# Second attention of a mixture-of-experts kernel: the queries' product a step ahead, elu first, values ahead of sums, routing behind

**Trace summary.** How to read it: one execution, slowest core, us unless ns; L and a number is a source line. 1 busy time by engine, 2 the same in 40 slices (tenths; PEclk the granted TensorE clock), 3 DMA queues, 4 the chain that set the end, 5 groups by cost and what they waited for, 6 DMA issues and landing times.

```text
span 956.4 us, 22441 instructions
## 1 busy us (share of the span) xinstructions
PE 848.3 (89%) x7975; PEld 756.6 (79%) x7975; DVE 698.9 (73%) x1809; ACT 575.5 (60%) x1185; POOL 624.9 (65%) x601
## 2 busy tenths in 40 slices
PE   3799999999699988986888888888899799999997
PEld 3588788888698888983666666655799799999996
DVE  7778877876467887884788987887664565668686
ACT  5755654444466656765877776754375475756562
POOL 4157767777006767584788887875777777767663
PEclk9999999999899998997999999998899899999999
DMA  9799991118278988841111111111966777799996
GB/s 265 241 407 398 398 353 48 50 61 299 88 234 247 278 274 262 268 130 57 36 41 37 38 38 39 42 42 38 332 197 215 241 247 268 246 312 336 345 348 192
DMA packets 130990, 191.06 MB, mean 200 GB/s; under 512 B 15808, under 2 KB 85952, under 8 KB 130752
## 3 DMA queue, kind: packets, MB, share of 16 engines
q1 hardware_dynamic: 96720, 141.21, 43.6%
q0 software_dynamic: 16640, 34.37, 11.2%
q10 hardware_dynamic: 17520, 14.06, 4.7%
HBM read 110.74 MB, written 80.97 MB: 200 GB/s over the span
## 4 chain that ended last, share of the span: by engine, by line
PE 54%; DVE 22%; issue 7%; ACT 6%; DMA 5%; SPq 5%; POOL 2%; DVEq 0%; ACTq 0%; POOLq 0%
PE pair L882 10%; PE pair L828 4%; PE pair L830 4%; PE pair L829 4%; PE pair L859 4%; PE pair L749 3%; PE pair L662 2%; PE pair L1016 2%; DVE a_en L1559 2%; ACT a_rows L1657 2%; DVE X L1492 2%; PE pair L669 2%; DVE stats_t L1127 2%; PE pair L963 2%; PE pair L670 2%
## 5 line engine op out<-in xcount | busy, mean ns | idle before, releaser
L1973 POOL DMA_INDIRECT sent<-a_rows,slot x224 | 222.3, 992 | 87.1 <-issue 53.6
L1984 POOL DMA_INDIRECT ex_joined<-outs,slot x128 | 134.9, 1054 | 102.0 <-DMA outs<-ex_tile_out 52.0
L2075 POOL DMA_INDIRECT back<-ex_tile_out,address x136 | 150.9, 1109 | 62.0 <-issue 33.2
L828 PE MATMUL pair<-ex_x_hi,ex_w_hi 128*128 128x256 f32 x497 | 148.6, 299 | 0.3
L830 PE MATMUL pair<-ex_x_hi,ex_w_lo 128*128 128x256 f32 x497 | 142.2, 286 | 0.0
L829 PE MATMUL pair<-ex_x_lo,ex_w_hi 128*128 128x256 f32 x497 | 142.1, 286 | 0.0
L882 PE MATMUL pair<-ex_stage,ex_hid 128*128 128x128 f32 x1136 | 132.5, 275 | 0.0
L882 PEld LDWEIGHTS pair<-ex_stage,ex_hid 128*128 128x128 f32 x1136 | 129.9, 192 | 0.0
L1692 ACT ACTIVATE ex_w_hi<-ex_stage 128x768 fp32r<-128x768 f32 (+1 forms) x72 | 67.5, 937 | 93.4 <-DMA ex_stage<-in_experts 93.4
L1811 ACT ACTIVATE ex_hid<-pair,ex_stage 128x256 f32<-128x256 f32 x284 | 107.3, 499 | 0.1
L1330 DVE TENSOR_TENSOR ex_w_lo<-ex_stage,ex_w_hi 128x768 fp32r<-128x768 f32 (+1 forms) x72 | 77.6, 1078 | 38.3 <-ACT ex_w_hi L1692 37.6
(11 more groups left out here) (247 smaller groups left out, 2001.3 us busy)
## 6 DMA issues: line engine op xcount, KB each, us to landing
ex_stage<-in_experts SPq DMA_DIRECT2D x72, 578.0 KB, 5.1
outs<-v_heads SPq DMA_DIRECT2D x8, 4352.0 KB, 32.9
ex_stage<-in_experts SPq DMA_DIRECT2D x72, 320.0 KB, 3.8
ex_tile_in<-sent SPq DMA_DIRECT2D x72, 128.0 KB
outs<-ex_tile_out SPq DMA_DIRECT2D x71, 128.0 KB
ex_joined<-back ACTq DMA_DIRECT2D x15, 512.0 KB, 8.0
ex_tile_in<-sent SPq DMA_DIRECT2D x54, 132.0 KB
X<-in_x SPq DMA_DIRECT2D x16, 256.0 KB, 5.3
```

What stands on the lines that cost most here:

```text
L828: pe.matmul(o[:, of_half], wh, x_hi[i % 2][:, of_half], start=True, stop=False)
L1973: pool.indirect_dma_start(out=sent[layer], out_offset=bass.IndirectOffsetOnAxis(ap=slot_i[layer][k][:, s, j:j + 1], axis=0), in_=rows[laye ...
L1984: pool.indirect_dma_start(out=joined[g % NJOIN][:, j, k, :], out_offset=None, in_=outs, in_offset=bass.IndirectOffsetOnAxis(ap=slot_i[0][k ...
L2075: pool.indirect_dma_start(out=back, out_offset=bass.IndirectOffsetOnAxis(ap=address[i % NSIDE][:, s // HALF, s % HALF:s % HALF + 1], axis= ...
```

**Starting point.**

| | before |
|---|---|
| time, median of 3 | 954.53 us (lowest 951.84) |
| profiled execution, its own time | 957.79 us |
| its span | 956.4 us |
| TensorE busy (matmul) | 848.3 us (89%) |
| VectorE busy | 698.9 us (73%) |
| GpSimd busy | 624.9 us (65%) |
| ScalarE busy | 575.5 us (60%) |
| second attention, from the first q product to the last output product | about 435 to 685 us of the span |

**Reference program.**

```python
def _L1_attn_ref(x, Wq, bq, Wk, bk, Wv, bv, Wu, bu, Wo, bo, scale):
    q = x @ Wq.T + bq
    u = silu(x @ Wu.T + bu)
    k = x @ Wk.T + bk
    v = silu(x @ Wv.T + bv)
    q, k, v = map(to_heads, (q, k, v))      # 8 heads of 16
    q, k = elu(q), elu(k)
    energy = einsum('bhnd,bhmd->bhnm', q, k) * mask      # causal, no softmax
    out = einsum('bhnm,bhmd->bhnd', energy, v)
    out = u * rms_norm(out, scale)
    return out @ Wo.T + bo
```

**Modification.** TensorE issues the q product of group g+1 near the end of the step of group g, ahead of `gather(e, 1)`; the first one stands before the loop. The values' product `v_of` moves ahead of the column sums. ScalarE does both exponentials of elu, q's and k's, first in the step; the tanh of the values goes ahead of `keep_sums`, and `queries1` from behind the second copy of energies to just behind `keep_sums`. VectorE does q's elu first in the step, and k's elu right behind the first mask. The first half of collecting the first layer's results (`collect0(n, 0)`) moves from before k's elu to behind the second mask, and several parts of the routing move to other slots, among them a new slot 1 behind it.

```diff
-    {5: ((3, 1, "a"), (0, 1, "b"), (2, 1, "c")), 6: ((0, 1, "d"),), 7: ((3, 1, "e"),), 8: ((3, 1, "f"),), 9: ((3, 1, "g"),), 10: ((3, 1, "h"),),
-     11: ((3, 2, "a"), (0, 2, "b"), (2, 2, "c")), 12: ((0, 2, "de"), (2, 2, "f")), 13: ((3, 2, "g"), (0, 2, "h"), (2, 3, "ab")),
-     14: ((3, 3, "c"), (0, 3, "d"), (2, 3, "e")), 15: ((3, 3, "f"), (0, 3, "i"), (2, 3, "k")), 16: ((3, 3, "m"), (0, 3, "l"), (2, 3, "g")),
+    {5: ((0, 1, "a"), (1, 1, "b"), (2, 1, "c")), 6: ((0, 1, "d"),), 7: ((1, 1, "e"),), 8: ((1, 1, "f"),), 9: ((1, 1, "g"),), 10: ((1, 1, "h"),),
+     11: ((0, 2, "a"), (1, 2, "b"), (2, 2, "c")), 12: ((0, 2, "d"), (1, 2, "e"), (2, 2, "f")), 13: ((0, 2, "g"), (1, 2, "h"), (2, 3, "ab")),
+     14: ((3, 3, "c"), (0, 3, "d"), (2, 3, "e")), 15: ((0, 3, "f"), (1, 3, "i"), (2, 3, "k")), 16: ((0, 3, "m"), (1, 3, "l"), (2, 3, "g")),
...
 # TensorE, q_of(g)
-                pe.wait_ge(xT_ready, NG + columns_before(1, g + LEAD))
-                pe.wait_ge(logits_here, NG + GPS)
+                twice = len(COLUMNS[1].get(g + LEAD - 1, ())) > 1
+                pe.wait_ge(xT_ready, NG + columns_before(1, g + LEAD - (0 if twice or g == 0 else 1)))
+                if g == 0:
+                    pe.wait_ge(logits_here, NG + GPS)
...
+            q_of(0)
             for step in range(LEAD, STEPS1):
...
                 if new:
-                    q_of(g)
                     k_of(g)
                 if old:
                     energies(e, 0)
...
+                if new:
+                    v_of(g)
                 if has_sums(1, step):
...
-                if new:
-                    v_of(g)
                 if has_sums(1, step):
                     pe.wait_ge(sums_here, sums_upto(1, step))
...
                     output1(y)
+                if g + 1 < NG:
+                    q_of(g + 1)
                 if old:
                     gather(e, 1)
...
 # VectorE
+                if new:
+                    elu_plus_one(q1_exp, g, 0, e1[0], q1[g % 2], q1_max)
                 if 0 <= x < NG:
                     add_attention1(x)
                 route(1, step, 3)
-                if new:
-                    elu_plus_one(q1_exp, g, 0, e1[0], q1[g % 2], q1_max)
                 if old:
                     mask_energies(e, 0)
+                if new:
+                    elu_plus_one(k1_exp, g, 1, e1[1], k1, k1_max)
                 route(1, step, 0)
-                for n in STATS[1].get(step, ()):
-                    collect0(n, 0)
-                if new:
-                    elu_plus_one(k1_exp, g, 1, e1[1], k1, k1_max)
...
                 if old:
                     mask_energies(e, 1)
+                for n in STATS[1].get(step, ()):
+                    collect0(n, 0)
+                route(1, step, 1)
                 if new:
                     units1(g)
                     state1(g)
...
 # ScalarE
                 if new:
                     minus_exp(q1_done, g, 0, e1[0], q1_max, q1_exp)
+                    minus_exp(k1_done, g, 1, e1[1], k1_max, k1_exp)
                 if last:
                     squares(y)
...
+                if new:
+                    tanh1(v1_done, g, 0, th1[0], v1_ready, v1_tanh)
                 if has_sums(1, step):
                     keep_sums(1, step, 0 if last else P, P * (1 + len(LOGITS[1].get(step, ()))))
                 if new:
-                    minus_exp(k1_done, g, 1, e1[1], k1_max, k1_exp)
-                    tanh1(v1_done, g, 0, th1[0], v1_ready, v1_tanh)
+                    queries1(g)
...
                 if new:
-                    queries1(g)
                     tanh1(u1_done, g, 1, th1[1], u1_ready, u1_tanh)
```

More of the change, by code:

```diff
@@ L1588, in vector_program @@
                 route(1, step, 3)
-                if new:
-                    elu_plus_one(q1_exp, g, 0, e1[0], q1[g % 2], q1_max)
                 if old:
                     mask_energies(e, 0)
-                route(1, step, 0)
-                for n in STATS[1].get(step, ()):
-                    collect0(n, 0)
                 if new:
                     elu_plus_one(k1_exp, g, 1, e1[1], k1, k1_max)
+                route(1, step, 0)
                 for n in STATS[1].get(step - 1, ()):
```

**Estimate beforehand.** The prediction took a ring of waits between TensorE and VectorE to set the second attention's step. A gain of 0.5 us in some 14 steps, 7 us of 954.5, gave 947 us, range 938 to 956.

**Effect.** The edit cost 0.6% of the run time.

| | before | after |
|---|---|---|
| time, median of 23 runs each | 952.39 us | 957.36 us |
| ratio after to before | | 1.006, 95% interval 1.0039 to 1.008 |
| profiled execution, its own time | 957.79 us | 961.45 us |
| its span | 956.4 us | 960.0 us |
| twelve steps of the second attention, in the profiled execution | 177.06 us | 184.24 us |

The account below looks back on a forecast made before the run.

Parts of the forecast that it names:

- The wait for k's elu goes: Second attention: TensorE's u product stands 1.51 us per step for k's elu; the change removes this wait.
- The moved collecting gives about 0.8 us back: Collecting moved between VectorE's second mask and u's gate product returns about 0.8 of the 1.51 us saved per step.
- The bound from VectorE's load: In second-attention steps VectorE is busy 13.12 of 14.70 us, leaving 1.6 us idle to give, so 21 us cannot come out.
- the sum: Second attention: 0.5 us of gain per step in some 14 steps, 7 us of 954.5.
- The strongest way to the other side: Collecting ahead of u delays gate product and state by more than the wait saved, say 0.5 us in 14 steps: 961 us.

**Why the prediction was wrong.**

The time was forecast at 947 us, in a range of 938 to 956 us. That was 7 us under 954.5 us, the median of the first three runs. It came out at 957.36 us against 952.39 us for the kernel before, 0.6% slower (interval 0.4% to 0.8%).

**The main cause.** Parts of the routing, 0.9 to 2.9 us of VectorE's work in the steps that have one, were moved into the stretch between the second mask and the gate product of u. That product frees the PSUM bank of the transposes, and the masked state right behind it frees the output product. TensorE therefore stood up to 2.85 us at one place, and its granted clock fell to 1.2 GHz at or right behind five of its six waits of 1.9 us or more. With only this routing moved behind u and the state the kernel took 948.04 us, 0.9979 of the kernel before, where the whole change had 1.006. With only the collecting of the first layer's results moved behind, it stayed at 956.11 us, 1.0058.

**Where the loss lies.** All of it is in four steps that both collect and route: 68.0 us against 58.7 us. There the two fillers carry it together, as moving either one away leaves 63.6 us (routing moved) or 62.2 us (collecting moved). The other eight of the twelve steps looked at took 116.2 us, less than the 118.4 us before. With the routing moved they take 111.8 us, and with the collecting moved 121.0 us. So the routing also takes back gains that the change makes elsewhere.

**The wait for k's elu goes.** Right: it was 14.0 us over twelve steps, and the wait for q's elu another 8.4 us. Neither is left. But the 1.51 us that the forecast took for every step was the longest of this wait in the collecting steps; in the others of them it was 0.4 to 0.9 us, and q's elu had up to 1.4 us. Both together were 1.9 us a step on average.

**"The moved collecting gives about 0.8 us back" of 1.51 us.** This is the step that failed. It counted only the collecting, put the moved routing at nothing, and took steps to either collect or route. Four steps do both, and there 2.3 to 2.8 us of collecting and 0.9 to 1.8 us of routing stood ahead of u. In those four steps TensorE waited 9.0 us for u, 2.2 us a step, against 0.8 us in the forecast. In the last five of the twelve steps, which do not collect, the output product waited 7.3 us for the state instead of 2.6 us. The diff had all of this: its routing table puts one part into the new slot in each of ten steps, among them the four.

**The bound from VectorE's load.** The forecast had no more than 1.6 us of free VectorE time in a collecting step and so allowed only a part of the 1.51 us. That agrees with the runs but was not tested by itself. With the collecting and the routing both behind u, the four steps still took 63.7 us, against 58.7 us before, and TensorE waited 6.1 us there for q's elu, to which VectorE now came late.

**The clock was not in the sum.** The forecast valued a wait by its length. TensorE's idle time in fact fell by 1.5 us over the twelve steps, while its busy time rose by 8.7 us with the same instructions, and the mean granted clock went from 0.98 to 0.94. At most 6.8 us of the 8.7 us are the clock, by an estimate from the time that it was low (20.5 us against 7 us). With the routing moved behind, the clock was at 0.98 again and the busy time 4.9 us shorter. The Trainium skill, "TensorE: Matmul & The Clock Gate", Part 1, says that a monitor sets the clock by how busy TensorE has lately been, between the levels of 1.2 and 2.4 GHz. The trace agrees on the two levels: 1.06 and 1.92 us for the same eight products.

**The strongest way to the other side.** The forecast named the collecting ahead of u, with 961 us. The place and the mechanism were right. The owner was not the collecting alone: moving it away did not cure the loss, and moving the routing away did. Nor was the q product ahead of the last outputs to blame: with it put back the kernel took 960.89 us.

What stays open: how much of the loss is the clock's own, since no run kept the clock up with the waits in place; and whether the q product ahead is a gain, since the intervals with and without it overlap. Also open is why the four steps stay 3.5 to 5 us longer than before whichever work is moved. The new order of TensorE and ScalarE may be the reason: with VectorE's old list it cost 23 us, but its moves were not tested one by one.

**What to carry to other kernels.**

When fillers are moved in an engine's list, look for the instruction behind them that frees a buffer, and for who asks for that buffer next; the price is the other engine's wait there, not the filler's time. Add up everything that lands in one gap, step by step, from the tables of the schedule: two moves that fit alone may not fit together. Look also at the steps behind it, as work moved out of one step can make the next one late: with the collecting moved, four steps gained 5.8 us on the changed kernel and the other eight lost 4.8 us. Many short waits of TensorE can be cheaper than a few long ones of the same sum, because the clock may fall at a long one: here 27.5 us of idle time came with 7 us of low clock, and 25.9 us with 20.5 us. And an order tuned on two engines has to be changed on both: here each half alone cost 14 to 23 us.

**What the runs showed of the hardware.**

The clock did not fall at every wait, and the length of the wait alone does not decide it. In the kernel after it fell at or right behind waits of 2.85, 2.39, 2.23, 2.06 and 1.94 us, and not at those of 1.99, 1.59 and 1.22 us:

```profile
554.08 0.66 PE L609 MATMUL pair<-consts,a_rows 128*128 128x128 f32 x4 [1.99 <-DVE a_u L1550]
...
569.24 1.09 PE L609 MATMUL pair<-consts,a_rows 128*128 128x128 f32 x4 [1.94 <-DVE a_u L1550]
```

With both the collecting and the routing moved it did not fall at a wait of 2.18 us, but at one of 1.70 us. Where it fell, it stayed at 1.2 GHz for about 3.5 us or twice that.

VectorE's small product for `shift` took 0.15 us in the kernel before and up to 1.40 us in the kernel after. The timeline of the kernel after shows it beside GpSimd's mask:

```profile
510.52 1.40 DVE L1141 SCALAR_TENSOR_TENSOR shift<-moments,rstd 128x4 f32<-128x4 f32 x1
...
510.79 1.10 POOL L2096 TENSOR_SCALAR_AFFINE_SELECT a_en<-a_en 128x1024 f32<-128x1024 f32 x1
...
514.28 1.10 POOL L2096 TENSOR_SCALAR_AFFINE_SELECT a_en<-a_en 128x1024 f32<-128x1024 f32 x1
```

It ended at 511.92, and the mask at 511.89. The first half of the collecting, from 513.71 beside the second mask and GpSimd's product behind it, took 2.73 us, and the second half, the same four instructions with nothing of this kind beside them, 1.25 us. With the collecting moved behind u, the first instruction of the routing took 1.35 us beside the mask, and the next one of the same kind 0.29 us. VectorE's own mask of PSUM data, 1.22 us, was not lengthened by an overlap with GpSimd's. The Trainium skill, "SBUF — State Buffer", section "Who interferes with whom", says that an instruction of VectorE with two SBUF inputs contends with one of GpSimd that reads SBUF, and the trace agrees: `shift`, the collecting and the first routing instruction all read two tensors in SBUF. Here, moving such work to another gap moved the cost to what took its place.
